# Identity matrix transferred first, zero products on TensorE ahead of the first rows, and two groups of statistics moved behind the first centrings

## The diff under test

The constants are split into two transfers: the 128 columns of the identity stand behind the first rows of x, the rest behind the weights and biases. The column of -0.5 is written by GpSimd instead of being transferred, and the first root no longer waits for the constants. TensorE multiplies zeros with zeros twice (128 rows by 256 columns) before the weights' transposes and twice behind them; the results aren't used. The biases are rotated on VectorE behind the first normalisation, and transposed behind the rows. The statistics of groups 2 and 3 move from ahead of the first rope to behind the first two centrings. Waits follow (the biases of the expert layer now count on the router's semaphore); the diff leaves out the lists of names.

```diff
...
         ones_bf = sb("ones_bf", [P, P], BF16)
         later_bf = sb("later_bf", [P, P], BF16)
         zeros = sb("zeros", [P, ROW])
+        minus_half = sb("minus_half", [P, 1])
 
 
         xall = sb("xall", [P, TILES, D])
...
         @block.sync
         def _(sp):
             sp.dma_start(xall[:, 0:G], x_rows[:, 0:G]).then_inc(x_first_in, 16)
-            sp.dma_start(cst[:], cst_in).then_inc(consts_in, 16)
+            sp.dma_start(cst[:, 0:P], cst_in[:, 0:P]).then_inc(ident_in, 16)
             sp.dma_start(w_in[:, 0], wq).then_inc(w_loaded, 16)
             sp.dma_start(w_in[:, 1], wk).then_inc(w_loaded, 16)
             sp.dma_start(w_in[:, 2], wv).then_inc(w_loaded, 16)
             for n, bias in enumerate((bq, bk)):
                 sp.dma_start(b_row[n:n + 1, 0], bias.rearrange("(o d) -> o d", o=1)).then_inc(b_loaded, 16)
+            sp.dma_start(cst[:, P:CONST_N], cst_in[:, P:CONST_N]).then_inc(consts_in, 16)
             sp.dma_start(xall[:, G:TILES], x_rows[:, G:TILES]).then_inc(x_rest_in, 16)
             sp.dma_start(bv_all[:], bv.partition_broadcast(P)).then_inc(bv_loaded, 16)
             sp.dma_start(g_in[0:XH], ig_w).then_inc(g_loaded, 16)
...
             for n, bias in enumerate((ig_b, ig_b, fg_b, fg_b)):
                 sp.dma_start(gb_all[:, n], bias.partition_broadcast(P)).then_inc(nw_loaded, 16)
             sp.dma_start(nw_all[:], norm_w.partition_broadcast(P)).then_inc(nw_loaded, 16)
-            sp.dma_start(b1_rows[:], b1.rearrange("e (c p) -> (e c) p", p=P)).then_inc(b1_loaded, 16)
+            sp.dma_start(b1_rows[:], b1.rearrange("e (c p) -> (e c) p", p=P)).then_inc(r_loaded, 16)
             for h in range(2):
                 sp.dma_start(ctx_v[S * h:S * h + S], ctx_seq[:, :, S * h:S * h + S]).then_inc(ctxv_in, 16)
             sp.dma_start(rw[:], gate_w).then_inc(r_loaded, 16)
...
                 sp.dma_start(sorted_rows[e * REGION:(e + 1) * REGION].rearrange("(p k) c -> p k c", p=P),
                              zeros[:].unsqueeze(1).to_broadcast([P, REGION // P, ROW])).then_inc(zeros_out, 16)
 
-            sp.wait_ge(zero_row_set, 1)
+            sp.wait_ge(zero_row_set, 2)
             clear(0)
             clear(1)
             for g in range(1, GROUPS):
...
 
             def root(to, var, n):
 
-                return nc.gpsimd.tensor_tensor(to, var, const("minus_half").to_broadcast([P, n]), ALU.pow)
+                return nc.gpsimd.tensor_tensor(to, var, minus_half[:].to_broadcast([P, n]), ALU.pow)
 
             def rope_sum(g, n):
 
...
 
             pool.sem_inc(ctx_kept, 1)
             pool.sem_inc(yn_kept, 1)
+            nc.gpsimd.memset(zeros[:], 0.0).then_inc(zero_row_set, 1)
             nc.gpsimd.memset(v_blk[:], 0.0).then_inc(zeros_set, 1)
-            nc.gpsimd.memset(zeros[:], 0.0).then_inc(zero_row_set, 1)
+            nc.gpsimd.memset(minus_half[:], -0.5).then_inc(zero_row_set, 1)
             ones(v_blk, HD, 1)
-            pool.wait_ge(consts_in, 16)
+            pool.wait_ge(zero_row_set, 2)
             def x_root(n, a, b):
                 pool.wait_ge(a_var_ready, n)
                 root(a_rstd[:, a * G:b * G], a_var[:, a * G:b * G], (b - a) * G).then_inc(a_rstd_ready, 1)
...
 
             rope_sum(0, 0)
             rope_sum(0, 1)
+            pool.wait_ge(consts_in, 16)
             pool.wait_ge(q_part_ready, 1)
             pool.wait_ge(k_slot_ready, 1)
             for t in range(1, G):
...
                 to = w_t[:, dst].rearrange("p (i two) -> p two i", two=2)
                 scaled(to[:, 0], src[:, 1], -1.0).then_inc(w_ready, 1)
                 copy(to[:, 1], src[:, 0]).then_inc(w_ready, 1)
-            act.wait_ge(consts_in, 16)
             xn_copy(0)
             act.wait_ge(g_turned, 1)
             src = tp[1][:, 0:6 * XH].rearrange("p (a n h) -> p a n h", a=3, n=2)
             for twice in range(2):
                 copy(g_t[:].rearrange("p a (n c h) -> p a n c h", n=2, c=2)[:, :, :, twice], src).then_inc(g_ready, 1)
+            act.wait_ge(consts_in, 16)
             softmax(0, 0)
             softmax(1, 1)
             attend(0, first=True)
...
             x_stats(0)
             x_var_of(0, 1)
 
+            normalise(0)
             dve.wait_ge(b_loaded, 32)
             pairs = [b_row[:, i].rearrange("p (i two) -> p two i", two=2) for i in range(2)]
             V.tensor_scalar(pairs[1][:, 0], pairs[0][:, 1], -1.0, None, ALU.mult).then_inc(b_rotated, 1)
             V.tensor_copy(pairs[1][:, 1], pairs[0][:, 0]).then_inc(b_rotated, 1)
-            normalise(0)
             dve.wait_ge(b_turned, 1)
             V.tensor_copy(b_in[:].rearrange("p r n -> p (r n)"), pv[:, 0:4]).then_inc(b_ready, 1)
             dve.wait_ge(x_rest_in, 16)
             x_stats(1)
             x_var_of(1, 2)
-            x_stats(2)
-            x_stats(3)
-            x_var_of(2, GROUPS)
             dve.wait_ge(b_ready, 1)
+            dve.wait_ge(consts_in, 16)
             rope(0, 0)
             rope(0, 1)
 
...
             values(0, 0)
             centre(0, 0)
             centre(1, 1)
+            x_stats(2)
+            x_stats(3)
+            x_var_of(2, GROUPS)
             attend(0, first=True)
             with dve.Fori(1, GROUPS - 1) as g:
                 attend(g)
...
             log_sigmoid(GROUPS - 2)
             attended(GROUPS - 1, 1)
             y_stats(GROUPS - 1, 1)
-            dve.wait_ge(r_loaded, 32)
+            dve.wait_ge(r_loaded, 48)
             dve.wait_ge(rw_summed, 1)
             V.scalar_tensor_tensor(rw_mid[:], hx_b[0][:, 0:E], -1.0 / D, rw[:], ALU.mult, ALU.add).then_inc(rw_mid_ready, 1)
             for g in range(2):
...
 
             def turn_weights():
 
-                pe.wait_ge(consts_in, 16)
+                pe.wait_ge(ident_in, 16)
                 pe.wait_ge(w_loaded, 16 * 3)
                 for n in range(3):
                     T.transpose(bank[n][:, 0:D], w_in[:, n], ident).then_inc(w_turned, 1)
+
+            def turn_biases():
+
                 pe.wait_ge(b_rotated, 2)
                 for n in range(2):
                     o = T.transpose(pv[:, 2 * n:2 * n + 2], b_row[:, n], ident[0:2, 0:2])
...
                         beside(g, i + 1, first, last)
                     weigh(g, i - 1)
 
+            def stir(n):
+
+                for _ in range(n):
+                    mm(turn_b[:, 0:2 * P], zeros[:, 0:P], zeros[:, 0:2 * P])
+
+            pe.wait_ge(zero_row_set, 2)
+            stir(2)
             turn_weights()
+            stir(2)
             turn_xn(0)
+            turn_biases()
             pe.wait_ge(w_ready, 7)
-            pe.wait_ge(b_ready, 1)
             project(0, 0, first=True)
             project(0, 1, first=True)
             pe.wait_ge(g_loaded, 32)
...
             scores(0, 1)
             pe.wait_ge(ones_set, 2)
             pe.wait_ge(g_ready, 2)
+            pe.wait_ge(b_ready, 1)
+            pe.wait_ge(consts_in, 16)
             attend(0, first=True)
             with pe.Fori(1, GROUPS - 1) as g:
                 attend(g)
...
 
             pe.wait_ge(bf_ready, 2)
             pe.wait_ge(decay_consts, 4 + 2 * GROUPS)
-            pe.wait_ge(r_loaded, 32)
+            pe.wait_ge(r_loaded, 48)
             mm(hx_b[0][:, 0:E], const("ones"), rw[:]).then_inc(rw_summed, 1)
             for g in range(2):
                 for pp in range(2):
...
             ranks(GROUPS - 1)
             totals()
 
-            pe.wait_ge(b1_loaded, 16)
             T.transpose(bank[3][:, 0:E * FC], b1_rows[:], ident[0:E * FC, 0:E * FC]).then_inc(b1_turned, 1)
...
```

More of the change, by code:

```diff
@@ L57 @@
           ("causal", S), ("pick", S), ("quarter", 4), ("slot", 4), ("xslot", 4), ("head_j", 4),
-          ("tile_half", 8), ("number", TILES), ("thr", TILES), ("nth", SLOTS), ("e_low", E), ("e_high", E), ("e_region", E), ("row", 1), ("minus_half", 1), ("backend_eps", 1)]
+          ("tile_half", 8), ("number", TILES), ("thr", TILES), ("nth", SLOTS), ("e_low", E), ("e_high", E), ("e_region", E), ("row", 1), ("backend_eps", 1)]
 CONST_AT, CONST_N = {}, 0
@@ L100, in constants @@
     put("e_region", REGION * np.arange(E))
-    put("minus_half", -0.5)
     put("backend_eps", BACKEND_EPS)
@@ L317, in build @@
         (x_first_in, x_rest_in, consts_in, w_loaded, b_loaded, g_loaded, bv_loaded, nw_loaded, r_loaded,
-         ctx_in_s, ctxv_in, expert_in, b1_loaded, b2_loaded, b1_turned, b1_ready, rows_out, rows_late, zeros_out, zero_row_set) = (sem(n) for n in (
+         ctx_in_s, ctxv_in, expert_in, ident_in, b2_loaded, b1_turned, b1_ready, rows_out, rows_late, zeros_out, zero_row_set) = (sem(n) for n in (
             "x_first_in", "x_rest_in", "consts_in", "w_loaded", "b_loaded", "g_loaded", "bv_loaded",
-            "nw_loaded", "r_loaded", "ctx_in_s", "ctxv_in", "expert_in", "b1_loaded", "b2_loaded", "b1_turned", "b1_ready", "rows_out", "rows_late", "zeros_out", "zero_row_set"))
```

(1 more changed line is left out.)

## The computation

```python
x = x + attn(layernorm(x), wq, bq, wk, bk, wv, bv)          # x: 32 x 64 x 128, 16 heads of 8, rope on q and k
x = x + xattn(layernorm(x), ctx, ctx, igate, fgate, norm_w) # 8 heads of 16, matrix decay from gates
x = x + ffn(layernorm(x), gate_W, gate_b, W1, b1, W2, b2)   # 8 experts, each token goes to its best one

def attn(x):
    xq, xk, xv = x @ wq.T + bq, x @ wk.T + bk, x @ wv.T + bv
    q, k = rope(xq, cos, sin), rope(xk, cos, sin)
    return softmax(q @ k.T / sqrt(8)) @ v
```

## The kernel as it stood

| what | value |
|---|---|
| measured time, median of 3 runs | 254.62 us (254.56 to 256.9) |
| the profiled execution's own time | 255.75 us |
| its span in the trace | 253.9 us |
| busy: PE, DVE, ACT, POOL | 85%, 71%, 53%, 60% |
| granted TensorE clock in 0 to 34 us | 1.00 in each stretch asked for |
| variances of group 0 written (DVE L939) | 4.91 us, for 0.17 us |
| busy from 24 to 34 us: PE, DVE, POOL | 7.59, 9.85, 8.37 us of 10 |
| busy from 34 to 60 us: PE, DVE, POOL | 24.72, 24.88, 13.03 us of 26 |

### Profiler output for the unedited kernel

One profiled execution on the slowest core, in us unless ns is written; L12 is line 12 of the kernel. 1 busy time (PEld: TensorE's weight loads), 2 busy tenths in 40 slices (PEclk: granted clock), 3 DMA queues, 4 the chain that ended last, 5 costly groups with the idle time before them and its releaser, 6 DMA issues.

```text
span 253.9 us, 6510 instructions
## 1 busy us (share of the span) xinstructions
PE 215.9 (85%) x1999; PEld 175.3 (69%) x1999; DVE 181.1 (71%) x537; ACT 134.0 (53%) x310; POOL 152.1 (60%) x163
## 2 busy tenths in 40 slices
PE   0876879899999999996999898967549599999991
PEld 0435558767887788785778687756444399999980
DVE  2768999989899898969665897998988433333320
ACT  2202375954445444864475756324362288888850
POOL 3248959325942695257324679847777347777763
PEclk9999999999999999999799999999658999999997
DMA  6699999979926993799200000003122633333100
GB/s 196 157 178 338 295 269 221 199 198 230 222 69 174 232 224 78 211 222 227 47 3 3 1 4 0 0 0 128 62 86 105 145 107 96 92 104 93 46 17 0
DMA packets 33712, 32.23 MB, mean 127 GB/s; under 512 B 6479, under 2 KB 30598, under 8 KB 33684
## 3 DMA queue, kind: packets, MB, share of 16 engines
q1 hardware_dynamic: 32180, 28.73, 48.8%
q0 software_dynamic: 1504, 3.16, 3.6%
HBM read 11.88 MB, written 20.46 MB: 127 GB/s over the span
## 4 chain that ended last, share of the span: by engine, by line
PE 49%; DVE 25%; issue 11%; DMA 5%; ACT 4%; POOL 3%; SPq 1%; POOLq 1%; ACTq 0%; DVEq 0%
PE bank L1442 42%; PE bank L1502 3%; DVE smax L1005 3%; DMA xall<-in_x 2%; DVE prob L1009 2%; DVE d_lhs L1259 2%; DMA sorted_rows<-srow,dest 2%; PE bank L1798 2%; DVE srow L954 1%; DVE srow L1193 1%; DMA yn_t_all<-sorted_rows 1%; POOL rot L443 1%; PE bank L1537 1%; ACT d_rhs L647 1%; DVE xn L972 1%
## 5 line engine op out<-in xcount | busy, mean ns | idle before, releaser
L1442 PE MATMUL bank<-k_slot,q_part 128*128 128x256 f32 x128 | 34.6, 394 | 3.4 <-DVE k_slot L1131 2.7
L656 ACT ACTIVATE prob<-prob 128x512 f32<-128x512 f32 x32 | 20.2, 630 | 32.2 <-DVE prob L1009 31.9
L630 POOL DMA_INDIRECT out<-v_blk,tile_token x23 | 22.8, 990 | 16.0 <-issue 11.2
L1427 DVE TENSOR_TENSOR v_blk<-bank,yn_t_all 128x128 f32<-128x128 f32 x23 | 6.7, 292 | 31.8 <-PE bank L1442 31.8
L882 ACT ACTIVATE prob<-bank,b_t 128x128 f32<-128x128 f32 x92 | 26.1, 365 | 6.3 <-PE bank L1442 6.2
L1005 DVE TENSOR_REDUCE smax<-bank 128x8 f32<-128x512 f32 x32 | 24.8, 774 | 2.6 <-PE bank L1442 2.5
L1442 PEld LDWEIGHTS bank<-k_slot,q_part 128*128 128x128 f32 x128 | 21.8, 189 | 6.4 <-issue 4.2
L1442 PEld LDWEIGHTS bank<-v_blk,prob_t 128*64 128x64 f32 x512 | 21.7, 137 | 6.2 <-issue 4.4
L1442 PE MATMUL bank<-w_sb,prob 128*128 x184 | 25.0, 279 | 1.1 <-ACT prob L882 1.1
L647 ACT ACTIVATE prob_t<-bank 128x512 f32<-128x512 f32 x32 | 17.5, 594 | 12.8 <-PE bank L1502 12.7
L1442 PE MATMUL bank<-v_blk,prob_t 128*64 128x18 f32 x512 | 23.3, 213 | 1.0 <-ACT prob_t L647 1.0
(11 more groups left out here) (213 smaller groups left out, 511.7 us busy)
## 6 DMA issues: line engine op xcount, KB each, us to landing
sorted_rows<-zeros SPq DMA_DIRECT2D x8, 2056.0 KB, 20.5
yn_t_all<-sorted_rows SPq DMA_DIRECT2D x23, 128.5 KB, 2.1
w_sb<-in_L_ffn_W SPq DMA_DIRECT2D x1, 2048.0 KB, 10.1
ctx_tok<-in_ctx SPq DMA_DIRECT2D x4, 256.0 KB, 3.0
ctx_v<-in_ctx SPq DMA_DIRECT2D x2, 512.0 KB, 8.8
xall<-in_x SPq DMA_DIRECT2D x1, 768.0 KB, 5.4
cst<-constants SPq DMA_DIRECT2D x1, 581.0 KB, 4.4
ctx_t_all<-in_L_ffn_b SPq DMA_DIRECT2D x1, 512.0 KB
```

The source lines that it names most:

```text
L630: pool.indirect_dma_start(out_rows, bass.IndirectOffsetOnAxis(ap=tile_token[:, s:s + 1], axis=0), f_out[:, s, :], None, bounds_check=TOK - ...
L656: nc.scalar.activation(prob[:, i % 4], prob[:, i % 4], ACT.Exp, scale=HD ** -0.5).then_inc(exped, 1)
L1442: mm = lambda o, a, b, start=True, stop=True: T.matmul(o, a, b, start=start, stop=stop, skip_group_check=True)
```

## Forecast, written ahead of the run

The opening was taken as bound first by TensorE, with VectorE nearly saturated at the centrings and both busy afterwards. Sum: 254.62 - 2.8 (opening gain) + 1.3 (moved statistics) = about 253.1 us, range 250.6 to 256.2.

## Measured

New time over old: 0.9939, so faster.

Over 20 executions of each kernel the median fell from 256.29 us to 255.16 us. The ratio of the changed kernel to the one before is 0.9939, with a 95% interval from 0.9915 to 0.9963, so the change takes off about 0.6%; the two medians are 1.13 us, or 0.4%, apart. Two of the three executions listed in front (254.56 and 254.62) were among the lowest of the kernel before; the later comparisons all go by ratios.

The account below looks back on a forecast made before the run.

Parts of the forecast that it names:

- TensorE's speed: First projections: half speed, 0.83 us a record against 0.49 later; zero products bring full speed earlier, taken as 2.5 to 3.
- upper case: Full speed at the first projection: last rope starts near 12.2 instead of 16.14, scores come 4 us earlier.
- The earlier root: First reciprocal roots, at 5.79 behind the constants, variances ready at 5.08: 0.7 us off the path to the projections.
- The price of the moved statistics: Statistics of groups 2 and 3 delay group 1's normalisation into GpSimd's root and memsets: 0.7 to 3.7 us, average 1 to 1.5.
- 1,077 ns tile: Normalisation record in the kernel before, taken to show VectorE and GpSimd sharing; another such record took 334 ns.
- The difference stays to the end: After the opening, VectorE and TensorE are both busy, so the net gain, 254.62 to about 253.1 us, lasts to the end.

Follow-up runs that it names:

- the fifth: Changed kernel with five more zero products (128 by 256) between the products for v and the first scores; ratio 0.9944 to the kernel before.

## Review

### Why the prediction was wrong: the lead didn't stay to the end, and two terms were mis-sized

**The main cause.** The kernel is 0.6% faster (ratio 0.9939, interval 0.9915 to 0.9963; 0.9934 when repeated) because the opening is shorter: in the profile the first scores start at 17.12 us instead of 20.14. Two edits make that together. Zero products before the transposes of the rows bring TensorE to full speed, so the eight matmul records of the first projections take 3.67 us instead of 6.63; and the statistics of groups 2 and 3 no longer stand ahead of the first rope on VectorE, so that it can take up the projections when they come. With the statistics put back alone the ratio was 1.0026 (0.9995 to 1.0058) and the scores started at 19.51, although the projections still took 3.67 us. Without the zero products it was 0.9966 (0.9926 to 1.0006), the projections took 6.37 us and the scores started at 19.13. That the place of the statistics matters is shown by the time. What carries it isn't fully separated: in that profile the granted clock was 0.50 from 17 to 23 us, and a profile of the changed opening with 0.50 there had the scores 2.0 us earlier but the rope of group 1 at 32.57 beside 32.77. That the zero products carry a part is shown by the traces (2.0 us at the scores and at the rope of group 1, where the clock stayed at 1.00), while in the time their share isn't resolved.

**TensorE's speed: right.** The prediction read from 0.83 us a record at the first projections and 0.49 us later that they ran at half speed, at 1.2 instead of 2.4 GHz, though the granted clock was printed as 1.00, and expected that unused products would end that earlier, for 2 to 4 us at the scores. It was 3.0. Its upper case doesn't follow from its own numbers: eight records at 0.49 instead of 0.83 us save 2.7, with 0.7 for the root 3.4 us and not 4, and the last rope would start near 12.7, not 12.2. It started at 13.12. The printed 1.00 has its reason in the trace: its first record of the clock begins at 15.44 us in the kernel before and at 8.89 in the changed one, and ahead of it 1.00 is printed without a record. The Trainium skill says in "TensorE: Matmul & The Clock Gate", section "Part 1: The HAM clock gate", that the default state is throttled and that activity releases the throttle. This case agrees: with the second pair of zero products, the one between the weights' and the rows' transposes, the eight records took 3.67 us in four of five profiles and 5.41 us in the fifth, without it 6.37 to 6.67 us in all three.

**The earlier root: worth nothing at the projections.** The prediction counted 0.7 us because the first root no longer waits for the constants. The projections started at 9.41 instead of 9.47 us. The root did come earlier (5.45, from 5.79) and the rows were being normalised from 6.52 on, but the second pair of zero products held TensorE, at half speed, to 7.77 (5.86 and 1.91), and the rows' transposes started only at 7.57. Without that pair the projections started at 8.73 and 8.85 us: the saving is real and is spent on getting the clock up. Of those 0.74 and 0.62 us the root explains 0.56 and 0.44 (5.23 and 5.35, from 5.79); that the rest comes from the biases' transposes, which now stand behind the rows', is argued and not shown.

**The price of the moved statistics: right in kind, too high.** The prediction put 0.7 to 3.7 us, on average 1 to 1.5, because VectorE would meet GpSimd's root and memsets in its normalisation. It was 0.5: the lead is 3.02 us at the scores and 2.49 at the rope of group 1. The statistics take 2.56 us there (20.91 to 23.47). What the prediction left out is that they also delay the normalisation until GpSimd's masks are done (22.21 and 1.04 us), so its four tiles took 1.11 us instead of the 2.60 us with the masks beside them, and the cast that waits for the memsets waited 3.19 instead of 3.72 us. 2.56 - 1.49 - 0.53 gives 0.54. The same can be read on GpSimd, whose second memset lets VectorE go in both kernels (the cast ends at 32.41, the memset at 32.38; in the changed kernel at 29.92 and 29.88): before, its root followed the masks without a wait, and now it waits 0.39 us for the variances.

The prediction took the 1,077 ns tile for a sharing of the two engines. It was rather a wait: that tile was as long as one of the masks beside it (1.05 and 1.04 us), where an undisturbed one takes 334 ns. The Trainium skill, "SBUF — State Buffer", section "SBUF: two separate sides", says that the port pair that VectorE and GpSimd share is an exclusive lock: a GpSimd instruction, or a VectorE instruction of the kinds that use the pair, holds it to its end when it starts first, and the other waits. That tile and the cast beside the memsets agree; the root doesn't, since the tiles that began inside its 1.67 us (23.64 to 25.31) still took 337 to 343 ns.

**"The difference stays to the end": wrong, and the step that failed.** The prediction reasoned that TensorE and VectorE are both busy, so the lead of the opening would stay to the end of the kernel. It does for 90 us, and very exactly: from the rope of group 1 to the last root between the attentions it is 90.1 to 90.2 us in all eight profiles. Behind that it doesn't. Of the 2.4 us at 121 us, 2.2 are left when the last addresses of the expert slots are written, 1.0 at the first product with the second expert weights, and 0.6 at the end of the span. In that stretch the changed kernel's granted clock was at half while the first expert's products ran, and that of the kernel before was not. First the windows of the changed kernel (from:to, length, busy time of TensorE, of its weight loads, of VectorE, ScalarE and GpSimd, granted clock, DMA share, GB/s):

```profile
198.00:200.00 2.00, 1.24 (x10) 1.05 (x10) 0.47 (x2) 0.06 (x1) 0.90 (x2) 1.00 0.87 208
200.00:202.00 2.00, 2.00 (x10) 2.00 (x11) 0.47 (x2) 1.52 (x5) 0.41 (x1) 0.51 0.23 64
202.00:204.00 2.00, 2.00 (x13) 2.00 (x13) 0.23 (x2) 1.34 (x6) 0.00 (x0) 0.64 0.30 91
```

And those of the kernel before:

```profile
200.00:202.00 2.00, 1.76 (x15) 1.72 (x16) 0.88 (x5) 0.32 (x2) 1.18 (x3) 1.00 0.73 155
202.00:204.00 2.00, 1.57 (x13) 1.33 (x12) 0.09 (x1) 1.53 (x6) 0.14 (x1) 1.00 0.17 47
```

The eight records of the second expert tile took 1.91 us in the changed kernel and 1.13 before. But the slow clock is the smaller part of that loss. TensorE took up the first three tiles of expert rows 2.27, 1.74 and 1.32 us earlier than in the kernel before, and for the second and third it had waited for their transfers (1.32 and 0.27 us). The third, in the kernel before and in the changed one:

```profile
201.31 0.27 PE L1798 MATMUL bank<-cst,yn_t_all 128*128 128x128 f32 x1
```

```profile
199.99 0.47 PE L1814 MATMUL bank<-cst,yn_t_all 128*128 128x128 f32 x1 [0.27 <-DMA yn_t_all<-sorted_rows]
```

From the last write of the slots to the first product with the second weights the kernel before took 6.6 us, and the changed kernel and its variants 7.3 to 10.4 us, all seven with a granted clock of about 0.5 in a part of it. With one profile of the kernel before, whether that one was lucky there or the change makes the stage longer stays open. That the two profiled executions are only 0.56 us apart (255.75 and 255.19), where the medians are 1.13 apart, speaks for luck. An edit that put three products between the first expert tiles gained nothing (ratio 0.9982, 0.9945 to 1.002).

**The sum.** The prediction came to 253.1 from 254.62 us, a ratio of 0.9940, and 0.9939 was measured. That the ratios meet is luck: nothing for the root instead of 0.7 us, 0.5 instead of 1.3 us for the statistics, and a lead that isn't kept whole to the end cancel each other. The measured 0.6% of 256.29 us is 1.6 us, and the medians are 1.13 us apart; both are less than the 2.5 us of the good opening. The measured median of 255.16 us lies in the range of 250.6 to 256.2, but the predicted 253.1 is 2 us below it: the base of three executions, 254.62, lay under the median of twenty, 256.29. From that median down to 253.1 it would have been 3.2 us, twice what was gained or more.

### What to carry to other kernels

Compare the duration of the first products with the same shape later on: a factor of about 1.7 there is a TensorE at half speed, whatever the printed clock says. Unused products helped here only when some stood right ahead of the rows' transposes (3.67 us; with only those ahead of the weights' transposes 6.67), and what they delay has to be counted too. Speed on one engine is worth what the next engine is free to take up, so look at what stands in its queue at the new arrival time. Work that is moved into a saturated stretch can cost much less than its own duration (here 0.5 of 2.56 us), if it moves a neighbour out of the way of another engine. And a lead at the start has to be followed to the end before it is counted.

### What the runs showed of the hardware that wasn't expected

- The same instructions gave different openings. In two profiles of the changed kernel the scores started at 17.0 to 17.1 us with the clock at 1.00, and in a profile with the same instructions up to the expert stage, where three products were added, they started at 17.52 with the clock at 0.50, and twelve records took 5.69 us. This moved the rope of group 1 from 30.8 to 32.6 us. Openings that differ by 1.8 us and entries into the expert stage that differ by 3 us would go a long way to the 5 us spread of one kernel's executions, and differences under 0.4% can't be read from ten executions.
- A VectorE cast of 128x16 that began beside a GpSimd memset didn't get in between that memset and the next: it took 3.19 to 3.72 us and ended with the second one.
- In two profiles TensorE was fast already in the second pair of zero products (1.33 and 1.52 us for it, 1.91 in the others), and the projections started at 8.68 and 8.81 us. In both the clock fell again before the scores; where the projections started at 9.3 to 9.4 us and took 3.67, it didn't. An earlier rise wasn't the better one here.
- Between the rope of group 1 and the last root between the attentions, 90 us later, eight profiles agree within 0.2 us. The variation lies in the stages where TensorE waits, ahead of that stretch and behind it.
